# Second attention's query and key scale and shift moved to the evacuation of their transposes, and the first layer's weight remainders begun with the first one-hots

### What is the reference?

```python
def _layernorm(x, gamma, beta):
    mu = jnp.mean(x, axis=-1, keepdims=True)
    var = jnp.mean(jnp.square(x - mu), axis=-1, keepdims=True)
    return (x - mu) * jax.lax.rsqrt(var + EPS) * gamma + beta
...
qp = _layernorm(q @ Wq, q_gamma, q_beta)
kp = _layernorm(k @ Wk, k_gamma, k_beta)
vp = v @ Wv
...
attn = jnp.einsum('bqhd,bkhd->bhqk', qh, kh) * scale
attn = jax.nn.softmax(attn, axis=-1)
x = jnp.einsum('bhqk,bkhd->bqhd', attn, vh).reshape(B, S, D)
return x @ Wo + bo
```

### Which lines change?

In the first router GpSimd waits for the first one-hot pair (`hot_ready`) ahead of its 16 remainders of `raw`. In the second attention GpSimd's scaling and shifting is gone, and so are the padded buffer and its zeroes. TensorE transposes the normalised q in two 128-column transposes, right behind those of k. VectorE evacuates them in four instructions that multiply by a column of gamma and add a column of beta, both zero for the heads of the other parity. ScalarE evacuates k in two activations with scale and bias. On VectorE the statistics of q and k move behind the division and the statistics of x. Hunks that only remove unused names or widen the buffer of the statistics of x are left out here.

```diff
@@ -209,16 +208,14 @@
             mask = sb("mask", [P, P])
             xn = sb("xn", [P, 2, D])
         else:
-            cols = {r: sb(r, [P, KC]) for r in ("ln_scale", "ln_bias")}
+            cols = {r: sb(r, [P, KC]) for r in ("ln_scale", "ln_bias", "q_gamma", "q_beta", "k_gamma", "k_beta")}
+            half, q_cols = sb("half", [P, PAR]), sb("q_cols", [P, 2, PAR, KC])
             spread, rw_raw, w_mean = sb("spread", [P, KC, P]), sb("rw_raw", [P, KC, E]), sb("w_mean", [P, 2, KC])
-            vec = {r: sb(r, [P, D]) for r in ("q_gamma", "q_beta", "k_gamma", "k_beta")}
-            qpad, qkn = sb("qpad", [P, PAR * QROW]), sb("qkn", [P, 2, D])
+            qkn = sb("qkn", [P, 2, D])
             qkst, qkmv, qkrs = sb("qkst", [P, 2, 6]), sb("qkmv", [P, 2, 2]), sb("qkrs", [P, 2, 2])
             floor = sb("floor", [P, 2, 2])
             before = core.rows_of(layer - 1)
             xz = sb("xz", [P, 2, D])
-            q_odd_even = qpad[:].rearrange("p (r w) -> p r w", r=PAR)[:, :, 0:D].rearrange(
-                "p r (m w) -> p r m w", w=PAR * DH)[:, :, :, 0:DH]
 
         S = [core.bank[j] for j in range(NJ)]
         PT = [core.bank[4], core.bank[5]]
@@ -255,8 +249,7 @@
         xrt_done, xrt_copied, lg_done, lg_copied = (sem(s) for s in ("xrt_done", "xrt_copied", "lg_done", "lg_copied"))
         if not first:
             xz_loaded = [sem("xz_loaded0"), sem("xz_loaded1")]
-            qk_mv, qk_var, qk_rstd, qk_norm, qk_scaled, qk_ready, floored = (
-                sem(s) for s in ("qk_mv", "qk_var", "qk_rstd", "qk_norm", "qk_scaled", "qk_ready", "floored"))
+            qk_mv, qk_var, qk_norm, floored = (sem(s) for s in ("qk_mv", "qk_var", "qk_norm", "floored"))
             qt_done, kt_done = sem("qt_done"), sem("kt_done")
 
         block = ctx.enter_context(nc.Block())
@@ -301,10 +294,8 @@
                     vector(mask, io["mask_1x1xSxS2_fk1"].rearrange("a b q k -> (a b q) k"))
                     vector(st["rb"], io["L0_ffn_router_b"].partition_broadcast(P))
                 else:
-                    for r in ("ln_scale", "ln_bias"):
-                        vector(cols[r], io[f"L1_ffn_{r}"])
-                    for r, dst in vec.items():
-                        vector(dst, io[f"L1_xattn_{r}"].partition_broadcast(P))
+                    for r, dst in cols.items():
+                        vector(dst, io[f"L1_{'ffn' if r.startswith('ln') else 'xattn'}_{r}"])
                     vector(rw_raw, moe.router.rearrange("(c p) e -> p c e", p=P))
                 vector(bo, io[f"L{layer}_xattn_bo"].partition_broadcast(P))
                 weight(wo, "Wo", wo_loaded)
@@ -343,7 +334,6 @@
             pool.memset(vsb[:, :, :, DH:DH + 1], 1.0).then_inc(init, 1)
             pool.memset(average[:], 1.0 / D).then_inc(init, 1)
             if not first:
-                pool.memset(qpad[:], 0.0).then_inc(init, 1)
                 pool.memset(floor[:], EPS).then_inc(init, 1)
             pool.memset(zeros[:], 0.0).then_inc(zeros_set, 1)
 
@@ -402,18 +392,6 @@
                 pool.tensor_tensor(qkrs[:, 1, :], qkrs[:, 0, :], core.minus_half[:, 0:2],
                                    ALU.pow).then_inc(qk_var, 1)
 
-            def qk_affine(t):
-                pool.wait_ge(qk_norm, 2 * (t + 1))
-                pool.tensor_tensor(qkn[:, 0, :], qkn[:, 0, :], vec["q_gamma"][:], ALU.mult).then_inc(qk_scaled, 1)
-                pool.tensor_tensor(qkn[:, 1, :], qkn[:, 1, :], vec["k_gamma"][:], ALU.mult).then_inc(qk_scaled, 1)
-                wait(pool, qt_done, t)
-                pool.wait_ge(qk_scaled, 2 * t + 1)
-                for r in range(PAR):
-                    pool.tensor_tensor(q_odd_even[:, r], as_parity(qkn[:, 0, :])[:, r],
-                                       as_parity(vec["q_beta"][:])[:, r], ALU.add).then_inc(qk_ready, 1)
-                pool.wait_ge(qk_scaled, 2 * t + 2)
-                pool.tensor_tensor(qkn[:, 1, :], qkn[:, 1, :], vec["k_beta"][:], ALU.add).then_inc(qk_ready, 1)
-
             def new_std(t, p):
                 pool.wait_ge(n_mv, t + 1)
                 pool.tensor_tensor(nvar[:, p, 0:1], nmv[:, p, 1:2], core.eps[:], ALU.add).then_inc(n_var, 1)
@@ -438,7 +416,7 @@
                 pool.tensor_copy(norm[:, t, 2:3], nrs[:, p, 0:1]).then_inc(n_kept, 1)
 
             if not first:
-                pool.wait_ge(init, 5)
+                pool.wait_ge(init, 4)
                 pool.wait_ge(vec_loaded, nvec)
 
             def body_first(i, p):
@@ -462,8 +440,6 @@
             def body_second(i, p):
                 if on(i + 1):
                     qk_std(i + 1, 1 - p)
-                if on(i + 1):
-                    qk_affine(i + 1)
                 if on(i + 3):
                     x_floor(i + 3, 1 - p)
                     x_bias(i + 3, 1 - p)
@@ -484,10 +460,10 @@
                 else:
                     wait(dve, floored, t - 1)
                 dve.wait_ge(x_loaded[0], 16)
-                dve.bn_stats(xst[:], X[:, t, :] if first else xz[:, p, :])
+                dve.bn_stats(xst[:, p, :], X[:, t, :] if first else xz[:, p, :])
 
             def x_aggregate(t, p):
-                dve.bn_aggr(xmv[:, p, :], xst[:]).then_inc(x_mv, 1)
+                dve.bn_aggr(xmv[:, p, :], xst[:, p, :]).then_inc(x_mv, 1)
 
             def q_evacuate(t):
                 dve.wait_ge(q_done, t + 1)
@@ -580,12 +556,27 @@
                 for r in range(PAR):
                     dve.tensor_scalar(bq_half[:, r, :], cols["bq"][:], half[:, r:r + 1], None, ALU.mult)
 
+            def q_affine(t):
+
+                dve.wait_ge(qt_done, t + 1)
+                wait(dve, s_done, t)
+                for r in range(PAR):
+                    for c in range(KC):
+                        last = dve.tensor_scalar(qT[:, r * KC + c, :], PT[1][:, c * P:(c + 1) * P],
+                                                 q_cols[:, 0, r, c:c + 1], q_cols[:, 1, r, c:c + 1], ALU.mult, ALU.add)
+                last.then_inc(qt_ready, 1)
+
             def prepare_second():
                 dve.wait_ge(vec_loaded, nvec)
+                dve.tensor_reduce(half[:], ident[:].rearrange("p (m r w) -> p r m w", r=PAR, w=DH), AX.XY, ALU.add)
                 for c in range(KC):
                     last = dve.tensor_copy(spread[:, c, :], cols["ln_bias"][:, c:c + 1].broadcast_to([P, P]))
                     dve.tensor_scalar(rw[:, c, :], rw_raw[:, c, :], cols["ln_scale"][:, c:c + 1], None, ALU.mult)
                 dve.wait_ge(w_loaded, 48)
+                dve.drain()
+                for a, name in enumerate(("q_gamma", "q_beta")):
+                    for r in range(PAR):
+                        dve.tensor_scalar(q_cols[:, a, r, :], cols[name][:], half[:, r:r + 1], None, ALU.mult)
                 for a, w in enumerate((wq, wk)):
                     dve.tensor_reduce(w_mean[:, a, :], w[:], AX.X, ALU.add)
                 dve.drain()
@@ -657,17 +648,14 @@
                     maximum(i, p, 3)
                     subtract(i, p, 2)
                     subtract(i, p, 3)
+                if on(i + 1):
+                    q_affine(i + 1)
                 if on(i - 2):
                     new_stats(i - 2, p)
                     dve.drain()
                     new_aggregate(i - 2, p)
-                if on(i + 2):
-                    qk_stats(i + 2)
                 if on(i - 1):
                     sums(i - 1)
-                if on(i + 2):
-                    dve.drain()
-                    qk_aggregate(i + 2)
                 if on(i + 4):
                     x_stats(i + 4, p)
                 if on(i - 1):
@@ -675,6 +663,10 @@
                 if on(i + 4):
                     dve.drain()
                     x_aggregate(i + 4, p)
+                if on(i + 2):
+                    qk_stats(i + 2)
+                    dve.drain()
+                    qk_aggregate(i + 2)
                 if isinstance(i, int) and i == -4:
                     prepare_second()
                 if isinstance(i, int) and i == -3:
@@ -702,7 +694,7 @@
 
                 act.wait_ge(qk_var, 2 * (t + 1))
                 wait(act, kt_done, t)
-                wait(act, qk_ready, 3 * t)
+                wait(act, qt_done, t)
                 for a in range(2):
                     act.activation(qkn[:, a, :], G[:, a * D:(a + 1) * D], ACT.Copy,
                                    scale=qkrs[:, 1, a:a + 1]).then_inc(qk_norm, 1)
@@ -711,12 +703,10 @@
                 act.wait_ge(kt_done, t + 1)
                 act.wait_ge(xnt_done, upto(t + 3))
                 wait(act, s_done, t)
-                act.copy(flat(kT), PT[0][:, D:2 * D]).then_inc(kt_ready, 1)
-
-            def qt(t):
-                act.wait_ge(qt_done, t + 1)
-                wait(act, s_done, t)
-                act.copy(flat(qT), PT[1][:]).then_inc(qt_ready, 1)
+                for c in range(KC):
+                    last = act.activation(kT[:, c, :], PT[0][:, D + c * P:D + (c + 1) * P], ACT.Identity,
```

(21 more changed lines are left out.)

### Where does the old version spend its time?

One profiled execution on the slowest core, in us unless ns is written; L12 is line 12 of the kernel. 1 busy time (PEld: TensorE's weight loads), 2 busy tenths in 40 slices (PEclk: granted clock), 3 DMA queues, 4 the chain that ended last, 5 costly groups with the idle time before them and its releaser, 6 DMA issues. The chain is left out here.

```text
span 2128.7 us, 49449 instructions
## 1 busy us (share of the span) xinstructions
PE 1871.6 (88%) x14620; PEld 1583.7 (74%) x14621; DVE 1158.0 (54%) x2712; ACT 840.2 (39%) x1757; POOL 892.2 (42%) x1471
## 2 busy tenths in 40 slices
PE   5999994379999999999985999999739988999997
PEld 4888883258888888888874677777538766888886
DVE  4787876963343333333333666666466664444443
ACT  2766665402222222222222666666532242222222
POOL 4877775502332323333223555555233322333333
PEclk9999997559999999999997999999869998999999
DMA  6511110201111111111114711111012213333332
GB/s 207 189 42 38 43 40 24 79 8 28 30 25 29 27 27 30 25 30 27 27 20 137 245 63 50 59 52 57 24 56 74 76 63 45 54 54 54 54 51 42
DMA packets 116454, 122.61 MB, mean 58 GB/s; under 512 B 21056, under 2 KB 105536, under 8 KB 116384
## 3 DMA queue, kind: packets, MB, share of 16 engines
q1 hardware_dynamic: 90224, 86.37, 12.9%
q0 software_dynamic: 26160, 35.34, 9.8%
HBM read 64.65 MB, written 48.63 MB: 53 GB/s over the span
## 5 line engine op out<-in xcount | busy, mean ns | idle before, releaser
L57 DVE TENSOR_TENSOR f0r_hT_low<-bank,f0r_hT_high 128x512 fp32r<-128x512 f32 x134 | 92.6, 691 | 335.7 <-ACT f0r_hT_high L1530 335.7
L1520 ACT ACTIVATE f0r_sg<-bank 128x512 f32<-128x512 f32 x134 | 80.0, 597 | 473.8 <-PE bank L1447 473.8
L1447 PE MATMUL bank<-high,f0r_xT_high 128*128 x536 | 180.7, 418 | 8.2 <-issue 7.5
L733 ACT COPY a_weightsT<-bank 128x512 f32<-128x512 f32 x256 | 147.5, 589 | 74.0 <-PE bank L900 71.0
L1447 PE MATMUL bank<-low,f0r_xT_high 128*128 x536 | 167.9, 395 | 0.0
L1447 PE MATMUL bank<-high,f0r_xT_low 128*128 x536 | 167.3, 393 | 0.0
L728 ACT ACTIVATE a_scores<-a_scores 128x512 f32<-128x512 f32 x256 | 161.4, 642 | 11.4 <-POOL a_scores L394 10.4
L900 PE MATMUL bank<-ident,a_scores 128*128 128x128 f32 x1024 | 155.5, 280 | 2.9 <-issue 2.5
L1673 POOL TENSOR_TENSOR f0r_turn_taken<-eps 128x1 f32<-128x1 f32 x67 | 12.8, 192 | 336.3 <-DVE f0r_index L1603 336.3
L394 POOL TENSOR_TENSOR a_scores<-a_scores,a_mx 128x512 f32<-128x512 f32 x128 | 131.7, 1039 | 46.7 <-DVE a_mx L529 46.7
L1520 ACT ACTIVATE f1r_sg<-bank 128x512 f32<-128x512 f32 x71 | 42.5, 598 | 251.7 <-PE bank L1447 251.7
(11 more groups left out here) (279 smaller groups left out, 4891.6 us busy)
## 6 DMA issues: line engine op xcount, KB each, us to landing
f1r_xin<-slots_in SPq DMA_DIRECT2D x71, 128.0 KB, 2.0
slots_in<-a_zeros SPq DMA_DIRECT2D x32, 258.0 KB, 2.6
a_ctxT<-ctx SPq DMA_DIRECT2D x64, 128.0 KB, 2.1
raw<-L_ffn_w SPq DMA_DIRECT2D x2, 4096.0 KB, 16.3
X<-a_xw SPq DMA_DIRECT2D x64, 128.0 KB, 2.0
sums<-a_xw SPq DMA_DIRECT2D x32, 128.0 KB, 1.9
raw_down<-L_ffn_w SPq DMA_DIRECT2D x1, 4096.0 KB, 18.9
rows<-r_rows SPq DMA_DIRECT2D x32, 128.0 KB, 1.7
```

Source lines behind the costliest of these rows:

```text
L57: return dve.tensor_tensor(out, whole, high.bitcast(F32), ALU.subtract)
L733: act.copy(PTs[:, j % 2, :], PT[j % 2][:]).then_inc(pt_copied, 1)
L1447: last = pe.matmul(out, lhs(a, c), w(b, c), start=start and number == 0 and c == 0, stop=stop and number == 2 and c == chunks - 1)
L1520: act.activation(sg[:, r, :], Gb[r][:], ACT.Silu).then_inc(silu_done, 1)
```

### How fast was the old version?

| What | us |
|---|---|
| time of the profiled execution | 2130.4 |
| span of its trace | 2128.7 |
| TensorE busy (matmul) | 1871.6 |
| VectorE busy | 1158.0 |
| ScalarE busy | 840.2 |
| GpSimd busy | 892.2 |
| first router, VectorE's first operation | 355.73 |
| first router, last of VectorE's remainders ends | 459.98 |
| second attention, 1383 to 1436: TensorE, VectorE, ScalarE, GpSimd busy of 53.00 | 48.60, 36.37, 35.52, 26.79 |
| second attention, from the scores of one tile to those of the next | 11.84 |

### What was predicted before the run?

VectorE's dependent chain was taken to bound the first router, TensorE, busy over nine tenths, the second attention. 2129 - 33 (router) - 18 (attention) = 2078 us, expected between 2066 and 2112 us.

### Faster or slower?

Faster: a run takes 0.6% less time than it did.

The changed kernel takes 2115.81 us (median of 4 runs, 2115.53 to 2118.46) against 2129.05 us for the kernel before (2128.51 to 2130.2), 13.2 us less. The ratio is 0.994, with a 95% interval of 0.9923 to 0.9957. The forecast was 2078 us.

The account below looks back on a forecast made before the run.

Parts of the forecast that it names:

- VectorE's dependent chain in the first router: First router: with GpSimd idle the chain reaches the first one-hot near 376 instead of 409.35 us, 33 us earlier.
- The one-hots, which then run beside GpSimd, are not held: First router: GpSimd's remainders do not hold the one-hots, the condition for the 33 us; about three in four.
- The argument for it: First router: one-hots, 0.29 us for 128 columns against 0.407 for 256, run about 1 ns a column, like unheld reductions.
- GpSimd needs 42 us for its 18 remainders: First router: GpSimd's 18 remainders take 42 us, as long as the 64 one-hots; VectorE's tail of 9 us follows.
- The second attention gains 0.5 to 0.6 us a turn: Second attention: two q transposes and the 0.24 us wait for ScalarE's copy go, 18 us over 32 tiles.
- VectorE has room for the evacuations: Second attention: VectorE has room for about 1 us more a turn.
- The strongest way to the other side: One-hots held, returning the 33 us with 18 longer waits, and evacuations delaying VectorE's maxima 0.3 us a turn: about 2140 us.
- held one-hots alone: First router: one-hots are held but VectorE's evacuations in the second attention do not delay its maxima; about 2112 us.

### Why was the forecast too low?

The kernel became 13.2 us faster instead of 51. The main cause: the second attention became 17.6 us shorter (two of q's four transposes are gone, and the scores no longer wait for ScalarE's copy of q), and the first router, from which another 33 us had been expected, became 2.8 us longer. (The two stages are read from one profiled execution of each kernel, whose spans differ by 14.6 us.) In the router GpSimd's remainders (weights less their rounded high part) no longer held VectorE's chain of small operations, but held its one-hots instead (the comparisons of a row of numbers with a token's slot): 18 operations before and 18 after. With the attention changed alone the kernel took 2115.26 us, as much as with the whole change (2115.81). With GpSimd's late start alone it took 2132.69 us against 2129.39 before.

- **VectorE's dependent chain in the first router is held by GpSimd's remainders, and runs free when they wait.** Right, and its size too. The first one-hot was forecast near 376 us and started at 375.34, and the chain became 34.75 us shorter, where 33 had been said.
- **The one-hots, which then run beside GpSimd, are not held.** This is the step that failed. While GpSimd worked, 18 one-hot operations took 2.3 to 2.4 us each instead of 0.3. This cost 37.6 us and took all of the chain's gain and 2.8 us more. When the one-hots read their numbers from PSUM, with two copies added for it and nothing else changed, none was held, and the kernel took 2086.72 us. So the holds, which the change moved but did not remove, are what was missing from the forecast, which had called free one-hots likely, about three in four.
- **The argument for it.** The forecast compared 0.29 us for a one-hot of 128 columns with 0.407 us for 256 columns of the same kind and read about 1 ns a column, the pace of reductions that GpSimd does not hold. But the first has one column operand and the second has two. Like with like, each with two column operands, reads differently. The one-hot of 67 columns and the rows of the shared experts, by tile (ns min/median/max), in the changed kernel:

```profile
L1297 DVE TENSOR_SCALAR r_hot_tile<-r_tile_no,r_of_slot,m_meta x128: 299/306/2394, 375.5 to 453.9; 128x67 f32<-128x67 f32 x128
```

```profile
L1330 DVE TENSOR_SCALAR f1s_xin<-X,m_norm x64: 398/408/552, 1561.6 to 1726.1; 128x256 f32 x52, 128x256 f32<-128x256 f32 x12
```

From 67 to 256 columns it is 408 - 306 = 102 ns, 0.54 ns a column. The same with the tensor in PSUM, the one-hot of 67 columns in the kernel whose one-hots read from PSUM, and q's evacuation of 128 columns in the changed one:

```profile
L1300 DVE TENSOR_SCALAR r_hot_tile<-bank,r_of_slot,m_meta x128: 330/342/350, 375.3 to 423.9; 128x67 f32<-128x67 f32 x128
```

```profile
L565 DVE TENSOR_SCALAR a_qT<-bank,a_q_cols x104: 399/401/411, 1188.0 to 1474.8; 128x128 f32<-128x128 f32 x104
```

Here it is 401 - 342 = 59 ns for 61 columns, 1 ns a column. In both pairs the arithmetic and the stage differ as well as the size. A check without that is the one-hots alone, from SBUF and from PSUM (medians): 276 and 346 ns for 128 columns, 306 and 342 ns for 67. PSUM costs 34 ns more for 61 columns more, again about half a nanosecond a column between the two paces. For comparison, the reductions of 128 and 256 columns in the two routers took 0.29 and 0.42 us, 1 ns a column. So these operations ran at twice the pace of the reductions with their tensor in SBUF and at the same pace with it in PSUM, and beside GpSimd's remainders the one-hots were held in the first case and not in the second. The paces rest on two sizes each, and no run changed the pace alone. The trace of before already had a hint of the place of the input: beside GpSimd a copy of 128 columns from PSUM took 0.29 us, one of 4 columns within SBUF 2.20. The Trainium skill, SBUF — State Buffer, in "Who interferes with whom", says that copies, casts and such operations of a tensor with a scalar contend with GpSimd in the mode that uses both of VectorE's port pairs, and that whoever starts first blocks the other fully. The runs agree: 18 of 192 one-hot operations were held, at 2.3 to 2.4 us, with their numbers in SBUF, and 0 of 192 with them in PSUM. The Trainium skill, VectorE: DVE Perf Modes, in "What auto-detection actually checks", gives the condition: a single source and the destination in SBUF, with their outermost dimensions both even or equal. The 67 columns on both sides are equal, and the trace shows them held.
- **GpSimd needs 42 us for its 18 remainders, as long as the one-hots, and VectorE's tail stays at 9 us.** Right: 376.16 to 417.67 us, and 8.6 us from the start of VectorE's own remainders to the next stage, before (453.08 to 461.70) and after (456.70 to 465.31). It made no difference, because the one-hots were stopped meanwhile: 7 pairs were done in the time that 64 would have taken.
- **The second attention gains 0.5 to 0.6 us a turn, 18 us in all.** Right: 0.6 us a turn, which is one tile of 128 tokens (11.84 to 11.24 in the turns read), and 17.6 us over the stage. Its parts came out a little differently. With two transposes of q added back the scores came every 11.46 us, so the transposes are worth 0.22 us a turn, where up to 0.3 had been allowed. Of the other 0.38 us, 0.31 lie between the transposes of the softmax weights and the scores (0.84 to 0.53 us), where TensorE's weight loads had waited 0.47 us for ScalarE's copy of q and now stand idle for 0.17. That is more than the 0.24 us at which the forecast put this wait; it had read it from TensorE's matmuls, whose ends are modelled. The remaining 0.07 us were not traced.
- **VectorE has room for the evacuations.** Right: they are done about 1.4 us before the scores start, and TensorE had no wait for them.
- **The strongest way to the other side.** Its first half, the held one-hots, came true with its price: the 33 us returned, and 2.8 us on top. The 2112 us given for held one-hots alone were 4 us short of the measured time. That figure left 1 us for longer waits (2129 - 18 = 2111), and the router lost 2.8. The price of a hold explains it: 37.6 us for 18 held one-hots are 2.09 us each, and 34.75 us for 18 held operations of the chain are 1.93. A free one-hot operation is followed by the next after 0.2 us, a free operation of the chain after 0.32, so there is more to lose. Of the other 2 us, 0.4 are the attention (17.6 us and not 18), and 1.4 are the difference between the profiled spans (14.6 us) and the medians (13.2), which belongs to no stage. Its second half, evacuations that delay the maxima, did not come.

### What carries over to other kernels?

Where GpSimd holds VectorE, moving GpSimd's work can change who is held and not how many: here it was 18 operations for 18 GpSimd instructions either way. Look at what VectorE will run beside it, and whether that can be held too. To be rid of the holds, change where VectorE reads: here a constant row read from PSUM cost 0.12 us a pair and saved 29 us. When a pace is read from two sizes of an operation, they must have the same operands.

On TensorE's own path, a transposed tile that is scaled and shifted at its evacuation needs no padded copy ahead of it. Two transposes fewer gave back 0.22 us a turn, what they take by their starts.

### What did the runs show of the hardware?

- GpSimd's remainders and VectorE's held operations take turns: 18 remainders, 18 held operations, with the chain before and with the one-hots after. GpSimd itself loses almost nothing: 2.40 us for a remainder beside the chain, 2.35 beside the one-hots, 2.36 beside one-hots that are not held (medians).
- The held time hardly depends on the size of the held operation: 2.20 us for a copy of 4 columns, 2.41 us for a one-hot of 128. The held operations of the chain took 1.91 to 2.39 us. Each hold thus cost nearly a whole remainder: 1.93 us in the chain, 2.09 among the one-hots.
- From PSUM, 128 columns take 346 ns with one column operand and one arithmetic step (one-hot) and 401 ns with two of each (q's evacuation), 55 ns more. The runs do not part the operand from the step.
